# Attention numerators with tokens on the partitions, a reciprocal by VectorE and y transposed by TensorE

### What does this kernel compute?

```python
xn = layernorm(x)                                   # x: (8, 8192, 1024)
q = (xn @ Wq + bq).reshape(b, n, 16, 64)            # k, v alike
q_prime = exp(einsum('bnhd,df->bnhf', q, wq_feat))  # 256 features a head
k_prime = exp(einsum('bnhd,df->bnhf', k, wk_feat))
k_sum   = k_prime.sum(axis=1)
D_inv   = 1 / (einsum('bnhf,bhf->bnh', q_prime, k_sum) + 1e-6)
context = einsum('bnhf,bnhd->bhfd', k_prime, v)
out     = einsum('bnhf,bhfd,bnh->bnhd', q_prime, context, D_inv)
attn    = out.reshape(b, n, 1024) @ Wproj + bproj
ffn     = xn @ W.T + b_ffn + (xn @ V_r) @ C.T
return x + attn + ffn
```

### What was edited?

The stationary operand of a numerator is now 128 features by 128 tokens of q', and 65 columns (64 of context, one of sums, in bf16 in `ctxs`) move; a head takes eight such matmuls, four in each of its two slots. Tokens lie on the partitions, and the sum is one column: VectorE adds 1e-6, takes the reciprocal of 128x4 and multiplies into `ytok`. For each pair of heads TensorE transposes four 128x128 blocks of `ytok` into a bank of the q features, and ScalarE copies them into `yT`. The two operations of ScalarE for 1/den and the copies into `ctxF` are gone, and the output matmuls wait for the copies of `yT` (`a_yt`) one k at a time.

```diff
--- before.py
+++ after.py
@@ -161,13 +161,19 @@
 
         xtok = sb("xtok", [128, 4, D], F32)
         xtok_b = xtok[:].rearrange("p a b -> p (a b)").bitcast(BF16)
-        ctxF = xtok_b[:, 4096:8192]
+
+        ctxs = xtok_b[:, 0:2112].rearrange("p (q c) -> p q c", q=32)
+
+        ytok = xtok_b[:, 4096:8192].rearrange("p (a d) -> p a d", a=4)
         stat = sb("stat", [128, 4, 12], F32)
         mv = sb("mv", [128, 4, 2], F32)
         lnv = sb("lnv", [128, 4], F32)
         rr = [sb(f"rr{i}", [128, 2, 4], F32) for i in range(2)]
 
         rb = sb("rb", [128, 4, T], F32)
+
+        den = sb("den", [128, 2, 4], F32)
+        rden = sb("rden", [128, 2, 4], F32)
         tmp = [sb(f"tmp{i}", [128, T], F32) for i in range(2)]
         xnb = [sb(f"xn{i}", [128, NC, T], BF16) for i in range(2)]
         xflat0 = [xnb[i][:].rearrange("p c t -> p (c t)") for i in range(2)]
@@ -233,6 +239,7 @@
         p_dn = sem("p_dn")
         p_qf = sem("p_qf")
         p_num = sem("p_num")
+        p_yt = sem("p_yt")
 
         v_ones = sem("v_ones")
         v_pb = sem("v_pb")
@@ -248,8 +255,9 @@
         v_xn = sem("v_xn")
         v_va = sem("v_va")
         v_cx = sem("v_cx")
-        v_cf = sem("v_cf")
         v_dn = sem("v_dn")
+        v_de = sem("v_de")
+        v_rd = sem("v_rd")
         v_y = sem("v_y")
 
         a_pl = sem("a_pl")
@@ -261,8 +269,7 @@
         a_kt = sem("a_kt")
         a_kp = sem("a_kp")
         a_qp = sem("a_qp")
-        a_ln = sem("a_ln")
-        a_R = sem("a_R")
+        a_yt = sem("a_yt")
         blk = _es.enter_context(nc.Block())
 
         def feature_major(dram, t, half):
@@ -566,6 +573,9 @@
                     pe.wait_ge(a_qp, 4 * P)
                 else:
                     pe.wait_ge(a_kp, 32 * NT)
+                if P >= 3:
+
+                    pe.wait_ge(a_yt, P - 2)
                 for fc in range(2):
                     for hh in range(2):
                         pe.matmul(QF[2 * hh + fc][:],
@@ -576,21 +586,33 @@
             def numerator(m):
 
 
-                H, fc = m // 2, m % 2
+                H, th = m // 2, m % 2
                 h = H % 16
-                if fc == 0 and H >= 2:
-                    pe.wait_ge(v_y, H - 1)
-                elif fc == 0:
-
-                    pe.wait_ge(v_cx, 8 * NT - 1 + H)
-                if H < 16 and m % 4 == 0:
-                    pe.wait_ge(v_cf, h // 2 + 1)
-                pe.wait_ge(a_qp, m + 1)
-                mm = pe.matmul(NUM[H % 2][:],
-                               ctxF[:, 256 * h + 128 * fc:256 * h + 128 * (fc + 1)],
-                               kp[m % 8][:], start=(fc == 0), stop=(fc == 1))
-                if fc == 1:
+                if th == 0:
+                    if H >= 2:
+                        pe.wait_ge(v_y, H - 1)
+                    else:
+
+                        pe.wait_ge(v_cx, 8 * NT - 1 + H)
+                    if H < 16 and H % 2 == 0:
+                        pe.wait_ge(v_cx, 8 * (NT - 1) + h // 2 + 1)
+                    pe.wait_ge(a_qp, 2 * H + 2)
+                for tc in (2 * th, 2 * th + 1):
+                    for fc in range(2):
+                        mm = pe.matmul(NUM[H % 2][:, 66 * tc:66 * tc + 65],
+                                       kp[(2 * H + fc) % 8][:, 128 * tc:128 * (tc + 1)],
+                                       ctxs[:, 2 * h + fc, 0:65],
+                                       start=(fc == 0), stop=(fc == 1))
+                if th == 1:
                     mm.then_inc(p_num, 1)
+
+            def y_transposes(P, bank):
+
+                pe.wait_ge(v_y, 2 * P + 2)
+                for tc in range(4):
+                    mm = pe.transpose(bank[:].bitcast(BF16)[:, 128 * tc:128 * (tc + 1)],
+                                      ytok[:, tc, 128 * (P % 8):128 * (P % 8 + 1)], idn)
+                mm.then_inc(p_yt, 1)
 
             def dense(kind, t, oc, k):
 
@@ -598,7 +620,9 @@
                 if k == 0 and kind == "o" and t == NT - 1 and oc >= 2:
 
                     if oc < 4:
+
                         pe.wait_ge(a_qp, 32 * NT)
+                        pe.wait_ge(a_yt, 8 * NT - 2)
                     else:
                         pe.wait_ge(v_dn, D_ - 3)
                 elif k == 0:
@@ -616,8 +640,8 @@
                     pe.matmul(bank[:], W2[:, k, 128 * oc:128 * (oc + 1)],
                               xn2[t % 4][:, k, :], start=(k == 0), stop=False)
                 else:
-                    if oc == 0 and k == 8:
-                        pe.wait_ge(v_y, 16 * (t + 1))
+                    if oc == 0:
+                        pe.wait_ge(a_yt, 8 * t + k - 7)
                     mm = pe.matmul(bank[:], W1[:, k - 8, 128 * oc:128 * (oc + 1)],
                                    yT[t % 2][:, k - 8, :], start=False, stop=(k == 15))
                     if k == 15:
@@ -638,17 +662,28 @@
                             pe.wait_ge(xn_in[(s + 1) % 4], 16 * ((s + 1) // 4 + 1))
                         for op in dense_at(s, u):
                             dense(*op)
+                    if u % 4 == 2 and m >= 10:
+                        pe.wait_ge(a_qp, 4 * (m // 4) + 1)
+                        y_transposes(m // 4 - 2, QF[0])
                     if m >= 4:
                         numerator(m - 4)
+
 
             last = dense_ops(NT)
             numerator(32 * NT - 4)
             numerator(32 * NT - 3)
-            for op in last[:8]:
+            for op in last[:4]:
                 dense(*op)
             numerator(32 * NT - 2)
             numerator(32 * NT - 1)
-            for op in last[8:]:
+            for op in last[4:10]:
+                dense(*op)
+            pe.wait_ge(a_qp, 32 * NT)
+            y_transposes(8 * NT - 2, QF[2])
+            for op in last[10:20]:
+                dense(*op)
+            y_transposes(8 * NT - 1, QF[3])
+            for op in last[20:]:
                 dense(*op)
 
 
@@ -723,19 +758,9 @@
                     ve.tensor_copy(acc, new).then_inc(v_cx, 1)
                     return
                 ve.wait_ge(v_cx, P - 7)
-                ve.tensor_add(acc, acc, new).then_inc(v_cx, 1)
-                if s == NT - 1:
-
-                    ve.wait_ge(v_cx, P + 1)
-                    out = ctxF[:, 512 * p:512 * (p + 1)].rearrange("p (h f c) -> p h f c", h=2,
-                                                                   f=2)
-                    acc4 = acc_of[:, p, :, :].rearrange("p (h f) c -> p h f c", h=2)
-                    for hh in range(2):
-                        ve.tensor_copy(out[:, hh, :, 64 * hh:64 * hh + 64],
-                                       acc4[:, hh, :, 0:64])
-                        mm = ve.tensor_copy(out[:, hh, :, 64 - 64 * hh:128 - 64 * hh],
-                                            acc4[:, hh, :, 64:65].to_broadcast([128, 2, 64]))
-                    mm.then_inc(v_cf, 1)
+
+                out = acc if s < NT - 1 else ctxs[:, 4 * p:4 * p + 4, 0:65]
+                ve.tensor_add(out, acc, new).then_inc(v_cx, 1)
 
             def ones(i):
                 ve.memset(vaug[i][:, :, :, 64:65], 1.0).then_inc(v_ones, 1)
@@ -847,16 +872,20 @@
                         middle_out(kind, g, bank)
 
             def y_out(H):
+
                 t, h = H // 16, H % 16
-                sl = slice(64 * (h % 2), 64 * (h % 2) + 64)
-                ve.wait_ge(a_R, H + 1)
-                if h == 0:
-                    if t == 0:
-                        ve.wait_ge(p_cx, 32 * NT)
-                    if t >= 2:
-                        ve.wait_ge(p_dn, DENSE_INDEX["o", t - 2, 7] + 1)
-                ve.tensor_mul(yT[t % 2][sl, h // 2, :], NUM[H % 2][sl, :],
-                              rb[sl, 2 + (H // 2) % 2, :]).then_inc(v_y, 1)
+                num = NUM[H % 2][:, 0:264].rearrange("p (a c) -> p a c", a=4)
+                ve.wait_ge(p_num, H + 1)
+                if H >= 2:
+                    ve.wait_ge(v_y, H - 1)
+                ve.tensor_scalar_add(den[:, H % 2, :], num[:, :, 64], 1e-6).then_inc(v_de, 1)
+                ve.wait_ge(v_de, H + 1)
+                ve.reciprocal(rden[:, H % 2, :], den[:, H % 2, :]).then_inc(v_rd, 1)
+                ve.wait_ge(v_rd, H + 1)
+                if t >= 1:
+                    ve.wait_ge(p_yt, 8 * (t - 1) + h // 2 + 1)
+                ve.tensor_mul(ytok[:, :, 64 * h:64 * h + 64], num[:, :, 0:64],
+                              rden[:, H % 2, :].unsqueeze(2).to_broadcast([128, 4, 64])).then_inc(v_y, 1)
 
             def dense_out(kind, t, oc):
                 ve.wait_ge(p_dn, DENSE_INDEX[kind, t, oc] + 1)
@@ -996,30 +1025,25 @@
                     ac.wait_ge(p_num, (m - 8) // 2 + 1)
                 ac.activation(kp[m % 8][:], QF[m % 4][:], AF.Exp).then_inc(a_qp, 1)
 
-            def inv_den(H):
-
-
-                o = 64 * (H % 2)
-                ac.wait_ge(p_num, H + 1)
-                if H >= 4:
-
-                    ac.wait_ge(a_R, H - 3)
```

(33 more changed lines are left out.)

### What did one profiled run look like?

One profiled execution on the slowest core, in us unless ns is written; L12 is line 12 of the kernel. 1 busy time (PEld: TensorE's weight loads), 2 busy tenths in 40 slices (PEclk: granted clock), 3 DMA queues, 4 the chain that ended last, 5 costly groups with the idle time before them and its releaser, 6 DMA issues.

```text
span 1524.4 us, 29320 instructions; the slowest of 8 cores (1516.5 to 1524.4 us)
## 1 busy us (share of the span) xinstructions
PE 1451.2 (95%) x9117; PEld 671.0 (44%) x9296; DVE 750.4 (49%) x1283; ACT 947.2 (62%) x1721; POOL 63.9 (4%) x82
## 2 busy tenths in 40 slices
PE   4988899999999999889999999999999999999998
PEld 2444454555555555533444444444444444444443
DVE  4265666666666663365444434444443443444432
ACT  5264465656656665667666666666666667666781
POOL 3000000000000000000000000000000000000000
PEclk9999999999999999999999999999999999999999
DMA  9865485555545532422223313323331331333131
GB/s 194 208 172 156 143 200 161 169 162 178 162 152 178 165 133 98 84 77 91 76 97 118 118 56 111 118 71 103 112 122 50 118 118 65 109 111 104 43 111 70
DMA packets 71844, 186.17 MB, mean 122 GB/s; under 512 B 8432, under 2 KB 16624, under 8 KB 69904
## 3 DMA queue, kind: packets, MB, share of 16 engines
q1 hardware_dynamic: 43408, 108.09, 22.2%
q0 software_dynamic: 28288, 76.19, 18.5%
HBM read 142.95 MB, written 50.39 MB: 127 GB/s over the span
## 4 chain that ended last, share of the span: by engine, by line
PE 85%; DMA 5%; DVE 4%; issue 3%; ACT 1%; DVEq 0%; ACTq 0%; SPq 0%; POOLq 0%
PE ps L616 14%; PE ps L621 14%; PE ps L608 13%; PE ps L465 12%; PE ps L472 12%; PE ps L589 7%; PE ps L571 4%; PE ps L411 4%; PE ps L437 3%; DMA xtok<-x_rows 2%; DMA rows_scratch<-rr 1%; DVE stat L666 1%; DMA W<-wk 1%; DMA rb<-rows_scratch 1%; PE ps L524 1%
## 5 line engine op out<-in xcount | busy, mean ns | idle before, releaser
L923 ACT ACTIVATE kp<-ps 128x512 bf16<-128x512 f32 x512 | 269.9, 601 | 145.0 <-PE ps L411 144.9
L858 DVE TENSOR_TENSOR yflat<-ps,rb 64x512 bf16<-64x512 f32 x256 | 175.7, 686 | 265.6 <-ACT rb L1012 263.0
L1007 ACT ACTIVATE rb<-ps 64x512 f32<-64x512 f32 x256 | 151.8, 593 | 215.5 <-PE ps L589 215.0
L997 ACT ACTIVATE kp<-ps 128x512 bf16<-128x512 f32 x512 | 264.9, 605 | 7.3 <-PE ps L571 4.2
L472 PE MATMUL ps<-W,xn 128*128 128x512 bf16 x976 | 248.1, 379 | 14.1 <-DVE yflat L712 5.5
L465 PE MATMUL ps<-xn,W 128*128 128x512 bf16 x979 | 250.7, 386 | 9.4 <-DMA W<-wk 3.4
L621 PE MATMUL ps<-yflat,W 128*128 128x512 bf16 x995 | 258.1, 379 | 1.5 <-issue 0.6
L589 PE MATMUL ps<-kp,xtok 128*128 128x512 bf16 x510 | 193.2, 379 | 2.1 <-DVE yflat L858 0.7
L1012 ACT ACTIVATE rb<-rb 64x512 f32<-64x512 f32 x256 | 161.3, 630 | 39.6 <-ACT rb L1007 3.4
L878 DVE SCALAR_TENSOR_TENSOR ctxacc<-ps,bsum_sb,xb 128x512 f32<-128x512 f32 x128 | 96.1, 750 | 134.6 <-PE ps L621 131.2
L621 PEld LDWEIGHTS ps<-yflat,W 128*128 128x128 bf16 x1024 | 96.4, 98 | 129.6 <-issue 19.9
(11 more groups left out here) (61 smaller groups left out, 1122.6 us busy)
## 6 DMA issues: line engine op xcount, KB each, us to landing
xb<-xT POOLq DMA_DIRECT2D x16, 2048.0 KB, 14.4
outT<-ctxacc SPq DMA_DIRECT2D x128, 256.0 KB, 2.0
xtok<-x_rows SPq DMA_DIRECT2D x14, 2048.0 KB, 12.6
xb<-xT SPq DMA_DIRECT2D x28, 1024.0 KB, 17.6
xn_scratch<-xn POOLq DMA_DIRECT2D x32, 512.0 KB, 5.6
xn<-xn_scratch POOLq DMA_DIRECT2D x8, 1024.0 KB, 9.2
xflat<-xn_scratch POOLq DMA_DIRECT2D x8, 1024.0 KB, 9.1
rb<-rows_scratch SPq DMA_DIRECT2D x14, 512.0 KB, 6.2
```

Of the source, the lines that this page charges most:

```text
L858: ve.tensor_mul(yT[t % 2][sl, h // 2, :], NUM[H % 2][sl, :], rb[sl, 2 + (H // 2) % 2, :]).then_inc(v_y, 1)
L923: ac.activation(kp[n % 8][:], KF[n % 4][:], AF.Exp).then_inc(a_kp, 1)
L997: ac.activation(kp[m % 8][:], QF[m % 4][:], AF.Exp).then_inc(a_qp, 1)
L1007: ac.activation(rb[o:o + 64, (H // 2) % 2, :], NUM[H % 2][64 - o:128 - o, :], AF.Ln, bias=1e-6).then_inc(a_ln, 1)
```

### How long did it take before?

| | before |
|---|---|
| time, median of 3 runs | 1526.56 us (1525.52 to 1527.47) |
| the profiled execution, its time and span | 1525.95 us, span 1524.4 us |
| spans of the 8 cores | 1516.5 to 1524.4 us |
| busy: TensorE matmul, VectorE, ScalarE | 95%, 49%, 62% |
| chain that ended last, share of TensorE | 85% |
| ln and exp for 1/den (L1007, L1012) | x256 each, 593 and 630 ns |
| product into yT (L858) | x256, 686 ns |
| exponentials of q' (L997) | x512, 605 ns |
| PE waits for others, 700 us to the end | at most 0.7 us for one releaser |

### What was predicted before the run?

TensorE was taken to bound the second pass (busy 722.8 of 727.4 us). Its stream changes by 64 + 28 - 110, 18 us less; 3 us of that gain go to turns and waits, so 1526.6 becomes 1511 us, range 1504 to 1522.

### Did it help?

Faster: a run takes 1.4% less time than it did.

The changed kernel took 1504.24 us (median of 4 runs, 1502.92 to 1505.11), beside 1526.05 us for the kernel before in runs alongside: a ratio of 0.9857, 95% interval 0.9844 to 0.987, or 22 us less. The forecast was 1511 us, in a range from 1504 to 1522; the measured time lies 0.2 us inside its lower end.

What follows compares the result with a forecast made beforehand.

Steps and rivals of the forecast that it cites:

- TensorE's stream: Second pass: 512 wide numerators removed, 110 us; 512 groups of four narrow ones, 64 us, and 512 transposes, 28 us, added.
- The prices: Second-pass matmuls, start to start: 0.215 us for 512 columns, 0.12 to 0.13 for four of 65, 55 ns a transpose.
- No new wait in the steady tiles: Second pass: numerator to y takes 0.8 us for 1.9, transposes stand over two slots behind their numerators; no new wait expected.
- VectorE's way for a head: Second pass: two 128x4 operations and a 256-column product, some 0.8 us with waits, where one of 686 ns was.
- The rival by which transposes or features would wait 0.2 us a pair: Second pass: waits for VectorE's queue or the shared bank add 26 us, about 1534 us; slower by over 0.2% had chance 0.09.
- ScalarE's relief gave nothing: Second pass: ScalarE loses two operations of about 0.6 us a head; they were off the path, so removal gives nothing.
- Its sum of 18 us: Second pass, TensorE: 64 us of narrow numerators plus 28 of transposes, less 110 of wide numerators, is 18 us less.
- the turn from matmul to transpose and for waits: Second pass, TensorE: an estimated 3 us taken from the 18 us gain.

### Why was the prediction right, and where it was off?

**The main cause is TensorE's stream.** The gain was forecast as the difference of what numerators gave up and what transposes took, and that is what was measured: it makes some 18 of the 22 us. With the numerators alone put back to 512 columns, everything else of the change kept, a full tile of the second pass went from 52.34 to 55.28 us and the pass grew by 45 us; with three of four transposes taken away it fell to 51.00 us and the pass shrank by 20 us. Wide numerators together with the transposes make a full tile 1.79 us longer than before the change, the price of its 32 transposes and nothing else. From these runs a wide numerator costs 92 ns more than four narrow ones (47 us for 512), and a transpose 56 ns (29 us for 512): net 18 us less in a pass without waits. The tiles agree: 14 times 1.15 us, 0.94 in the last stretch, and about 1.2 as the share of the first tile (28 times 92 ns, less 24 transposes).

**The prices were read in the right place.** The forecast took each price from matmuls of the same form in the kernel before, from start to start: 0.215 us for 512 columns, 0.12 to 0.13 for four of 65 columns with a new stationary each, 55 ns for a transpose. They came out as 0.215, 0.123 and 56 ns, and by the forecast's prices a full tile saves 1.0 to 1.3 us (32 times the difference of 0.215 and 0.12 to 0.13, less 32 times 0.055), where it saved 1.15. By their median durations, 379 ns against 193 a piece, the change would have looked like a loss of 201 us (2048 x 193 - 512 x 379); the recorded busy time of TensorE hardly moved (1451.2 to 1448.5 us), although 22 us were gained. The wide matmuls start 0.216 us apart and last 0.379 each, so the next one enters before the last has ended. The Trainium skill, "TensorE: Matmul & The Clock Gate", section "Back-to-back issue gap", gives N/2.4 + 2.5 ns at full clock as the gap of an isolated matmul; for 512 and 128 columns that is 215.8 and 55.8 ns, and the dense stream here shows 216 and 56. For 65 it is 29.6, where the run shows 31. For a stream of weight loads and matmuls the same section gives about 131 and 81 ns; the measured 216 and 56 ns differ from both, and the measurement decides.

**No new wait in the steady tiles: right.** The forecast argued that the transposes stand far enough behind their numerators, and that VectorE's queue has room. TensorE was busy for 600.0 of 600.0 us from 750 to 1350 us. VectorE's way for a head was sized at 0.8 us with its own waits and took 1.03 (0.16, 0.18 and 0.42 of work, the rest waits for its own results). That size was too small, and the slack covers it. The rival by which transposes or features would wait 0.2 us a pair, and the time reach 1534 us, did not occur.

**ScalarE's relief gave nothing: right for the full tiles.** With two operations of 64x512 a head back on ScalarE, its busy time in 600 us rose from 244 to 475 us and the full tiles stayed at 52.34 us. Only the first and last tile grew, by 1.7 us together; in the first, TensorE waited 0.6 us for ScalarE's copy of y, a wait that the kernel before could not have. For the first tile the claim is not shown: before the change VectorE waited there for ScalarE's results, and in this run nobody does.

**What was off: the size of the rest.** Measured by medians the kernel gained 22 us, the forecast said 15.5. Its sum of 18 us was right, and what it set beside the sum was not.
- 3 us were taken off for the turn from matmul to transpose and for waits. That cost is not there: four transposes and the next numerator follow one another in 0.22 us, the price of the transposes alone. This is the largest mis-sized term.
- The first tile of the second pass gained 3.2 us, 2.0 more than its share. The forecast was silent on VectorE's casts into the old context tile, which the change removes. Putting them back cost 0.7 us, all in that tile, since an operation that frees a bank for TensorE queues behind them. The other 1.3 us remain open. They don't come from the narrow numerators, since with the wide ones the first tile was still 1.5 us shorter than before the change. TensorE's waits for VectorE there fell from 5.8 us before to 4.3 after:

```profile
PE ps L542 <- DVE kt L839: 5.8, 11, 0.9
```

In the same tile VectorE had waited for ScalarE's 1/den, 4.4 us in four waits, with operations that free TensorE's banks queued behind the product that waited. In one such case (core 1) it waited 1.15 us, and TensorE then 0.36 us for the operation at 672.55:

```profile
671.94 0.68 DVE L858 TENSOR_TENSOR yflat<-ps,rb 64x512 bf16<-64x512 f32 x1 [1.15 <-ACT rb L1012]
672.55 0.67 DVE L832 TENSOR_TENSOR W<-ps,xb 128x512 bf16<-128x512 f32 x1
...
673.37 0.59 PE L524 MATMUL ps<-xn,W 128*128 128x512 bf16 x2 [0.36 <-DVE W L832]
```

After the change VectorE waits for ScalarE nowhere in this tile. So the shorter way from numerator to y may have paid for some of the 1.3 us; no run separates it from VectorE's shorter product.
- The rest lies outside the pass. From the start of VectorE's last operation to the end of the span there were 4.0 to 4.1 us on the eight cores before and 3.1 to 3.2 after, 0.9 less. It is the last output store: it took 2.9 us from issue to landing before and 2.0 after, where the median store took 2.0 us in both. Before, on core 1, an instruction fetch lies among its packets (8 KB, on a queue of its own):

```profile
q14 instruction: 1, 0.01, 0.5%
...
outT<-ctxacc SPq DMA_DIRECT2D x1, 256.0 KB, 2.9
```

and after, with no fetch in the window:

```profile
outT<-ctxacc SPq DMA_DIRECT2D x1, 256.0 KB, 2.0
```

This fetch is there on all eight cores of the kernel before and on none of the changed kernel or its variants. That it causes the longer store was not tested. The slowest core began the pass 0.7 us earlier (654.9 for 655.6); the cores of one run differ by about 8 us in that, so this is chance.

Together: 20.3 + 0.9 + 0.7, less 0.2 in the last output chunks, is 21.7 us, where the profiled span fell by 21.8 (1524.4 to 1502.6). Without the chance share and the end of the span, neither of which the forecast had, its 15.5 us stand against 20.3 measured in the pass.

### What carries over to other kernels?

When TensorE is the bound, cost a reshaped product by the spacing from start to start of matmuls of that same form, read in a stretch that is free of waits, and never by durations or busy time. Here an operand padded from one column of sums to 64 equal ones made TensorE stream 1024 columns a head for 520 that are needed; swapping which operand is stationary was worth 47 us and paid for 29 us of transposes. Before the columns are cut further, test where they stop setting the price: from 65 to 33 columns gave only half of what the columns promised.

### What did the runs show of the hardware that was not expected?

With 33 columns in each numerator matmul and not 65, a matmul with a new 128x128 stationary held the stream for 24.5 ns by subtraction (25 to 26 by the starts in the trace), and one of 65 columns for 31 ns, where the rate of the 512-column matmuls (0.42 ns a column) would give 14 and 27. The Trainium skill, "TensorE: Matmul & The Clock Gate", section "Back-to-back issue gap", states a floor of about 25 ns for 1 to 64 columns; the 24.5 ns agree with it. No run here tells whether that floor comes from the issue of the instruction or from the load of the stationary.

The turn between matmuls and transposes cost nothing that the trace shows. The q features, which use half of the rows, do have a turn, before and after the change alike. Before, they start 0.31 us after a wide numerator, where other matmuls start after 0.22; after, 0.22 us after four narrow ones, where others start after 0.13. On the way out, the next matmul starts 0.54 us after the first of the four features, which start two at a time, where two wide matmuls take 0.43. That is about 0.1 us at each end, 0.2 us a pair of heads.

The end of the kernel before shows a store of 256 KB that took 0.9 us longer than its like (2.9 us for 2.0) where one 8 KB instruction fetch fell among its packets, on all eight cores. No run varies this alone, so the fetch is not shown to be the cause.
